# Adaptive-norm block of a Mamba-2 mixer, an MLP and a ternary feed-forward network: another order of the setup, the feed-forward programs written out for all eight batches, and output products in four banks

## What was changed

In the setup SyncE's semaphore increments at the start go to TensorE, ACT copies the 96 constant rows of both `cright` tiles, and two transfers write the other rows out of a small tile; GpSimd did this before in the mixer's block. The second normalisation's power and its application are done in the setup, and the modulation rows are finished and stored in the mixer's block. ACT scales `wout`, and the first block's gates are applied slice by slice. In the MLP, ACT instead of GpSimd rounds `m2`, ahead of its first eviction, VectorE makes the rest of it right after, and the flag is summed within the last block. In the feed-forward stage all engines' programs are written out for the eight batch rows, except TensorE's branch for inexact weights; each chunk's output product has a bank of its own, and the products of the first two chunks over the first six slices of the hidden tile come before those over the last two.

```diff
@@ -118,7 +118,7 @@
             yield (u, "g", m)
         yield from ((u, "h1", m) for m in range(KF))
         yield from ((u, "h2", m) for m in range(KF))
-        yield from ((u, "o", j) for j in range(NC // 2))
+        yield from ((u, "o", c) for c in range(NC))
 
 
...
@@ -491,7 +488,6 @@
 
         @block.sync
         def _(sp):
-            start(sp, counts)
             w_mod = g["wmod"].rearrange("(k p) n -> p k n", p=P)
...
-            sp.wait_ge(s_modrow, 3)
-            sp.dma_start(mod_d, mod[:].rearrange("b i j d -> b (i j d)")).then_inc(s_store, 16)
-            sp.wait_ge(s_vec, 16 * vecs)
-            sp.wait_ge(s_store, 16)
+            sp.wait_ge(s_made, 2)
+            for r in range(2):
+                sp.dma_start(cright[r][99:LEFT, :, :], crow[99:LEFT, :].unsqueeze(1).to_broadcast([LEFT - 99, NH, P]))\
+                    .then_inc(s_right, 16)
 
         @block.scalar
         def _(act):
@@ -516,19 +512,20 @@
                     act.dma_start(dst, src).then_inc(s_vec, 16)
             act.wait_ge(s_ct, 16)
             nc.scalar.activation(ct[:], ct[:], ACT.Silu).then_inc(s_silu, 1)
+            act.wait_ge(s_made, 1)
+            nc.scalar.activation(cright[0][0:96, :, :], sel[:].unsqueeze(2).to_broadcast([96, NH, P]), ACT.Copy)
             act_normalise(act, 0, 0)
-            act.wait_ge(s_vec, 16 * vecs)
-            nc.scalar.activation(nega[:], nega[:], ACT.Exp).then_inc(s_a, 1)
-            act.wait_ge(s_mod, 1)
-            nc.scalar.activation(mod[:], mp[:], ACT.Copy).then_inc(s_modrow, 1)
-            act.wait_ge(s_modrow, 1)
-            nc.scalar.activation(mag[:], mod[:, :, 2, :], ACT.Abs, scale=2.0).then_inc(s_mag, 1)
+            nc.scalar.activation(cright[1][0:96, :, :], sel[:].unsqueeze(2).to_broadcast([96, NH, P]), ACT.Copy)
             for k in range(KD):
                 act.wait_ge(s_stage[k], 16)
                 nc.scalar.activation(win[0][:, k, :], stage[:, k, :], ACT.Copy).then_inc(s_high, 1)
+            act_normalise(act, 0, 1)
+            act.wait_ge(s_mod, 1)
+            nc.scalar.activation(mod[:], mp[:], ACT.Copy).then_inc(s_modrow, 1)
 
         @block.tensor
         def _(pe):
+            start(pe, counts)
             pe.wait_ge(s_ctb, 1)
             pe.wait_ge(s_wm[0], 16)
             for k in range(KD):
...
@@ -561,49 +558,46 @@
             layer_norms(0, 1)
             layer_norms(0, 2)
             layer_norms(0, 3)
-            dve.wait_ge(s_modrow, 1)
-            dve.tensor_scalar(mod[:, :, 1, :], mod[:, :, 1, :], 1.0, None, ALU.add).then_inc(s_modrow, 1)
-            dve.tensor_scalar(sign[:], mod[:, :, 2, :], 0.0, 0.5, ALU.is_ge, ALU.subtract).then_inc(s_sign, 1)
-            dve.wait_ge(s_sign, 1)
-            dve.wait_ge(s_mag, 1)
-            dve.scalar_tensor_tensor(out=mod[:, :, 2, :], in0=mag[:], scalar=0.5, in1=sign[:], op0=ALU.max,
-                                     op1=ALU.mult).then_inc(s_modrow, 1)
-            dve.wait_ge(s_a, 1)
-            dve.tensor_scalar(nega[:], nega[:], -1.0, None, ALU.mult)
             for k in range(KD):
                 dve.wait_ge(s_high, k + 1)
                 dve.tensor_tensor(win[1][:, k, :], stage[:, k, :], win[0][:, k, :].bitcast(F32), ALU.subtract)
 
         @block.gpsimd
         def _(pool):
-            pool.memset(ident[:], 0.0)
-            pool.memset(tri[:], 1.0)
-            pool.memset(sel[:], 0.0)
+            done = [0]
+
+            def in_turn(ins):
+                done[0] += 1
+                ins.then_inc(s_turn, 1)
+                pool.wait_ge(s_turn, done[0])
+
+            in_turn(pool.memset(sel[:], 0.0))
+            for j in range(3):
+                in_turn(pool.affine_select(out=sel[:], in_=sel[:], compare_op=ALU.not_equal, fill=-1.0, base=-NH * j,
+                                           pattern=[[-1, NH]], channel_multiplier=1))
+            pool.sem_inc(s_made, 1)
+            v = crow[96:LEFT, :]
+            in_turn(pool.memset(v, 0.0))
+            in_turn(pool.affine_select(out=v, in_=v, compare_op=ALU.is_ge, fill=NEVER, base=(LEFT - 96 - 4) * STRIP,
+                                       pattern=[[1, P]], channel_multiplier=-STRIP))
+            pool.sem_inc(s_made, 1)
+            in_turn(pool.memset(ident[:], 0.0))
+            in_turn(pool.affine_select(out=ident[:], in_=ident[:], compare_op=ALU.not_equal, fill=1.0, base=0,
+                                       pattern=[[-1, P]], channel_multiplier=1))
+            in_turn(pool.memset(tri[:], 1.0))
+            in_turn(pool.affine_select(out=tri[:], in_=tri[:], compare_op=ALU.is_ge, fill=0.0, base=0,
+                                       pattern=[[1, P]], channel_multiplier=-1))
+            pool_power(pool, 1)
             for j in range(2):
-                last = pool.memset(cleft[j][:], 1.0)
-            last.then_inc(s_made, 1)
-            pool.wait_ge(s_made, 1)
-            pool.affine_select(out=ident[:], in_=ident[:], compare_op=ALU.not_equal, fill=1.0, base=0,
-                               pattern=[[-1, P]], channel_multiplier=1)
-            pool.affine_select(out=tri[:], in_=tri[:], compare_op=ALU.is_ge, fill=0.0, base=0,
-                               pattern=[[1, P]], channel_multiplier=-1).then_inc(s_made, 1)
-            pool.wait_ge(s_made, 2)
-            for j in range(2):
+                in_turn(pool.memset(cleft[j][:], 1.0))
                 v = cleft[j][96:LEFT, :, :]
-                last = pool.affine_select(out=v, in_=v, compare_op=ALU.is_ge, fill=0.0,
-                                          base=(LEFT - 96 - 4) * STRIP, pattern=[[0, NC], [1, P]],
-                                          channel_multiplier=-STRIP)
-            last.then_inc(s_made, 1)
-            pool.wait_ge(s_made, 3)
-            for j in range(3):
-                pool.affine_select(out=sel[:], in_=sel[:], compare_op=ALU.not_equal, fill=-1.0, base=-NH * j,
-                                   pattern=[[-1, NH]], channel_multiplier=1).then_inc(s_made, 1)
-                pool.wait_ge(s_made, 4 + j)
+                in_turn(pool.affine_select(out=v, in_=v, compare_op=ALU.is_ge, fill=0.0,
+                                           base=(LEFT - 96 - 4) * STRIP, pattern=[[0, NC], [1, P]],
+                                           channel_multiplier=-STRIP))
             pool.sem_inc(s_fill, 1)
-            pool.tensor_scalar(pick[:].rearrange("k q (h d) -> k (q h) d", d=HD),
-                               sel[:].unsqueeze(2).to_broadcast([96, NH, HD]), -1.0, 0.0, ALU.mult, ALU.add).then_inc(s_made, 1)
-            pool.wait_ge(s_made, 7)
-            pool_power(pool, 1)
+            in_turn(pool.tensor_scalar(pick[:].rearrange("k q (h d) -> k (q h) d", d=HD),
+                                       sel[:].unsqueeze(2).to_broadcast([96, NH, HD]), -1.0, 0.0, ALU.mult, ALU.add))
+            pool_power(pool, 2)
 
     dabs = sb("dabs", [P, P])
...
+                if j == 1:
+                    sp.wait_ge(s_store, 16)
                 load(j + 1)
                 if j == 0:
+                    sp.wait_ge(s_modrow, 3)
+                    sp.dma_start(mod_d, mod[:].rearrange("b i j d -> b (i j d)")).then_inc(s_store, 16)
+                    sp.wait_ge(s_right, 32)
                     decay_left(0)
-                    sp.wait_ge(s_right, 2)
                     decay_right(0)
             for i in blocks:
...
+            def first_gates():
+                for m in range(XM):
+                    act.wait_ge(c_conv.sem, c_conv.at(0, m + 1))
+                    ins = nc.scalar.activation(xc[0][:, m, :], xc[0][:, m, :], ACT.Silu)
+                ins.then_inc(c_xc.sem, 1)
+                released(act, ("in", 0, QI - 1))
+                nc.scalar.activation(sz[0][:], sz[0][:], ACT.Silu).then_inc(s_z, 1)
+
...
-            normalise(0, 1)
+            def small_weights():
+                nc.scalar.activation(nega[:], nega[:], ACT.Exp).then_inc(s_a, 1)
+                act.wait_ge(s_wout, 16)
+                for f in range(QI):
+                    nc.scalar.activation(wout[:, f, :], wout[:, f, :], ACT.Copy, scale=rmsw[:, f:f + 1])
+                act.wait_ge(s_a, 1)
+                nc.scalar.activation(nega[:], nega[:], ACT.Copy, scale=-1.0).then_inc(s_a, 1)
+
+            act.wait_ge(s_vec, 16 * vecs)
             for S in range(FIRST, LAST):
                 q, i = divmod(S, NG)
...
                     if n == SOFTPLUS_AT:
                         softplus(j)
+                    if S == FIRST + SOFTPLUS_AT:
+                        small_weights()
                     if n in EVAC_AT:
                         conv_in(j, EVAC_AT.index(n))
...
+                if q == 0:
+                    pool.wait_ge(s_z, 1)
                 pool.tensor_tensor(yg[:], yg[:], sz[q // NC % 2][:, :, tokens(q)], ALU.mult).then_inc(c_yg.sem, 1)
 
-            pool_power(pool, 2)
-            for r in range(2):
-                pool.sem_inc(s_fill, 1)
```

(159 more changed lines are left out.)

46 lines of the change are left out of this document (2 added, 44 removed).

## The program it belongs to

```python
x = L0_attn_x                                  # (8, 1024, 256), float32
mod = (silu(c) @ wmod).reshape(8, 6, 1, 256)   # sa, ca, ga, sb, cb, gb
ga, gb = (2*(g >= 0) - 1) * maximum(abs(g), 0.25)
h = layernorm(x) * (1 + ca) + sa
x = x + ga * attn(h)
h = layernorm(x) * (1 + cb) + sb
x = x + gb * ffn(h)

def attn(x):                                   # Mamba-2 mixer, then an MLP
    zxbcdt = layernorm(x, ln_w, ln_b) @ in_proj_w        # z 512, xBC 768, dt 32
    dt = softplus(dt + dt_bias); A = -exp(A_log)
    xBC = silu(causal_conv1d(xBC, conv_w, conv_b))       # 4 taps
    y = ssd_scan(xh, dt, Bm, Cm, A) + D_skip * xh        # 32 heads of 16, state 128
    y = y * silu(z)
    y = y * rsqrt(mean(y**2) + 1e-5) * rms_w
    out = y @ out_proj_w + x
    h = layernorm(out, ln_w, ln_b)
    return relu(h @ mlp_w1 + mlp_b1) @ mlp_w2 + mlp_b2 + out

def ffn(x):                                    # ternary weights, scales per output
    h = silu((x @ w1.T) * s1) * ((x @ w2.T) * s2)        # 256 -> 1024
    h = gelu((h @ h1.T) * sh1)                           # 1024 -> 1024
    h = gelu((h @ h2.T) * sh2)                           # 1024 -> 1024
    return (h @ w3.T) * s3                               # 1024 -> 256
```

## The kernel as it stood

| | |
|---|---|
| time before, median of 3 runs | 2955.95 us (2952.26 to 2956.8) |
| profiled execution | 2960.77 us, span 2959.1 us, mean granted clock 0.972 |
| busy over the span | PE 93%, VectorE 60%, ACT 47%, GpSimd 22% |
| TensorE busy, 1580 us to the end | 1340.57 of 1380 us, granted clock 1.00 |
| TensorE busy, 0 to 40 us | 15.79 of 40 us |
| VectorE busy, 40 to 74 us | 33.02 of 34 us |
| first transposes of the mixer; first decay product | start at 32.25 us; at 79.78 us |
| last VectorE sum of the MLP; first product of the feed-forward stage | starts at 1574.96 us; at 1579.94 us |

### Profiler output for the unedited kernel

The page is one execution under the profiler, slowest core; times in us unless marked ns, Lnnn a source line. Parts: engine busy times, 40 slices in busy tenths (PEclk is TensorE's granted clock), DMA queues, the critical chain, the costliest instruction groups (busy, mean ns, idle before and its releaser), DMA issues. The chain is left out here.

```text
span 2959.1 us, 46148 instructions
## 1 busy us (share of the span) xinstructions
PE 2753.9 (93%) x17002; PEld 2071.6 (70%) x17002; DVE 1786.3 (60%) x3230; ACT 1394.1 (47%) x2405; POOL 637.6 (22%) x718
## 2 busy tenths in 40 slices
PE   4899999999999897999999999999999999999999
PEld 2455555555555554888887878878787877878787
DVE  6898999999999986677764333233333323333332
ACT  3877777777777774566553222222222222222221
POOL 4122222222222223000001222222222212222221
PEclk7899999999999999999999999999999999999999
DMA  2111010101010110532221000000000000000000
GB/s 66 33 44 37 22 38 29 38 23 38 22 38 22 38 38 31 169 139 66 69 66 31 15 17 15 1 17 15 17 15 17 15 1 17 15 17 15 17 15 8
DMA packets 103993, 99.46 MB, mean 34 GB/s; under 512 B 35800, under 2 KB 98520, under 8 KB 103008
## 3 DMA queue, kind: packets, MB, share of 16 engines
q1 hardware_dynamic: 102176, 96.36, 10.5%
q10 hardware_dynamic: 1600, 0.04, 0.0%
HBM read 68.00 MB, written 37.80 MB: 36 GB/s over the span
## 5 line engine op out<-in xcount | busy, mean ns | idle before, releaser
L1706 PE MATMUL fbank<-hid,fw 128*128 128x512 f32 x4096 | 962.3, 395 | 0.0
L1706 PEld LDWEIGHTS fbank<-hid,fw 128*128 128x128 f32 x4096 | 765.4, 187 | 187.7
L1849 DVE TENSOR_TENSOR hid<-fhf,hid 128x512 fp32r<-128x512 f32 x384 | 264.7, 689 | 703.9 <-POOL hid L1809 703.9
L1809 POOL TENSOR_SCALAR hid<-fhf 128x512 fp32r<-128x512 f32 x384 | 269.3, 701 | 1070.8 <-ACT fhf L1783 762.3
L1212 DVE SCALAR_TENSOR_TENSOR mh<-mh,gm 128x1024 f32<-128x1024 f32 x256 | 353.6, 1387 | 0.0
L918 ACT ACTIVATE mh<-ebank 128x512 f32<-128x512 f32 x512 | 294.2, 596 | 104.4 <-PE ebank L765 102.0
L1783 ACT ACTIVATE fhf<-fbank,sh2c 128x512 f32<-128x512 f32 x128 | 88.0, 687 | 382.6 <-PE fbank L1706 382.6
L765 PE MATMUL ebank<-cright,cleft 102*128 102x512 bf16 x512 | 210.6, 412 | 58.6 <-ACT mh L918 53.5
L778 PE MATMUL yin<-mh,xpad 128*32 128x128 f32 x4096 | 228.1, 297 | 30.3 <-DVE mh L1212 30.3
L752 PE MATMUL ebank<-ah,win 128*128 128x512 f32 x640 | 247.7, 430 | 5.2 <-ACT cin L951 5.2
L1783 ACT ACTIVATE fhf<-fbank,sh1c 128x512 f32<-128x512 f32 x128 | 87.9, 687 | 320.9 <-PE fbank L1706 320.7
(11 more groups left out here) (194 smaller groups left out, 4295.5 us busy)
## 6 DMA issues: line engine op xcount, KB each, us to landing
tok<-in_x SPq DMA_DIRECT2D x24, 512.0 KB, 4.9
tok<-x_d SPq DMA_DIRECT2D x17, 512.0 KB, 3.9
h_d<-in_h SPq DMA_DIRECT2D x16, 512.0 KB, 5.2
o_d<-tok SPq DMA_DIRECT2D x16, 512.0 KB, 2.9
fw<-h_d SPq DMA_DIRECT2D x2, 4096.0 KB, 15.3
out_x<-tok SPq DMA_DIRECT2D x16, 512.0 KB, 3.3
tok<-o_d SPq DMA_DIRECT2D x8, 512.0 KB, 3.9
mx<-in_x SPq DMA_DIRECT2D x8, 512.0 KB, 4.7
```

What stands on the lines that cost most here:

```text
L1706: mm = pe.matmul(bank[banks.slot(key)][:], w[:, k, m * P:(m + 1) * P].bitcast(dt), h[:, k, :].bitcast(dt), start=(k + n == 0), stop=(k == ...
L1809: pool.tensor_scalar(hid[i % 2][0][:, m, :], hf[j % 3][:], 1.0, 0.0, ALU.mult, ALU.add)\
L1849: dve.tensor_tensor(hid[i % 2][1][:, m, :], hf[j % 3][:], hid[i % 2][0][:, m, :].bitcast(F32), ALU.subtract).then_inc(c_lo.sem, 1)
```

## Expected

The prediction took the feed-forward stage as bound by TensorE at full clock and VectorE as busy throughout the mixer. Its sum, -20 - 11.5 - 19 - 0.7 + 4 = -47, gave 2909 us; it forecast 2908, range 2898 to 2922.

## Measured

New time over old: 0.9844, so faster.

| | before | after |
|---|---|---|
| time, median | 2954.72 us (4 runs, 2952.26 to 2956.8) | 2908.05 us (4 runs, 2902.6 to 2915.63) |
| ratio to before | | 0.9844, 95% interval 0.9819 to 0.987 |
| profiled execution, and its span | 2960.77, 2959.1 us | 2915.63, 2913.7 us |
| first transposes of the mixer | 32.25 us | 25.73 us |
| first transposes of xc (the first chunk) | 78.24 us | 59.16 us |

All marks but the first two rows and the ratio are start times in the two traces. So of the 45.4 us between the spans 32.0 lie in the feed-forward stage, and 19.1 were gained by the first chunk; the stages between gave back 5.7.

The account below looks back on a forecast made before the run.

Parts of the forecast that it names:

- Setup: Setup and first mixer block: earlier first transposes and a faster VectorE chain, 19 us in all, kept through the mixer.
- 9.5 us to the first transposes: Setup: earlier loads and the second normalisation's power run inside the block bring the first transposes near 22.5 instead of 32.25.
- the freed VectorE chain: First mixer block: without GpSimd's cright work, chain and taps gain some 10 us more, of which added ACT work takes 1.
- the 2.8 us for loads issued sooner: Setup: with SyncE's semaphore increments moved to TensorE, the whole chain starts about 2.8 us sooner.
- Loop ends: Feed-forward stage: TensorE idles 20.3 us at seven loop ends; straight code has no jump back, so 20 us come off.
- Output products: Feed-forward stage: 24 matmuls run before the hidden tile's last halves are needed, taking 11.5 of 11.9 us of waits off.
- 4 us lost at the start: MLP start: ACT waits for m2 and rounds it before its first eviction; evictions begin some 4 us later and TensorE follows.
- 0.7 won at the end: MLP end: the earlier flag sum saves about 0.7 us.
- The strongest way to a slower time: Straight code, eight times as long, fetched late: about 20 stalls of 3.1 us, 62 us, ending near 2971; slower given 0.03.

## Looking back

### Why the total came out as forecast, and which steps did not

The kernel went from 2954.72 to 2908.05 us, 47 us less, for two causes. The feed-forward stage, bound by TensorE, went from 1379.2 to 1347.1 us: TensorE no longer stalls at the loop ends while its code is loaded again, and the new order of the output products hides the waits for the last halves of the hidden tile. And the first chunk of the mixer starts at 59.16 us instead of 78.24, since the second normalisation no longer waits for the end of the setup, and GpSimd's long work on `cright` no longer holds VectorE up. The forecast of 2908 us met the measured 2908.05, yet several of its terms were off and made up for each other.

**Setup: the total right, its parts not.** The forecast gave 9.5 us to the first transposes and some 10, less 1 for ACT's added work, to the freed VectorE chain; it summed these to 19. The first was 6.5 (32.25 to 25.73 us), since one step failed: the 2.8 us for loads issued sooner. TensorE's 48 increments run until about 8.1 us, where SyncE's whole series had been done before 3.6, and the first statistics, which wait for one of them, started at 8.01 us against 8.15. A further 1.8 us lies open there: the normalised tile was finished at 23.94 us, and the transposes waited for the end of the setup's block, behind ACT's copy of the modulation rows.

The second part was 12.6 us: 46.0 us from the first transposes to those of xc before, 33.4 after. GpSimd's copies and fills of `cright` had held up VectorE: four stretches of its chain on 128x128 tiles took 2.95, 2.88, 3.14 and 4.45 us beside them, and 0.23, 0.29, 0.23 and 0.95 without them. That is 11.7 of the 12.6 us, and the first three of them ended each time about 0.1 us after a GpSimd instruction. No run moved this work alone, so the split rests on the traces. The Trainium skill's page "SBUF — State Buffer", under "Who interferes with whom", has VectorE and GpSimd share a pair of ports that one of them holds for a whole instruction; the 2.95 against 0.23 us agree with it.

With the new setup put alone into the kernel before, the first chunk's transposes came at 59.27 us and the mixer's last residual 15.8 us earlier. In the four traces with the new setup the last residual starts at 1156.1 to 1162.2 us, in the four with the old one at 1168.7 to 1179.7, so most of the shift is kept through the mixer. The 3 us that the traces show as lost on the way (1099.8 us before from the xc transposes to the last residual, 1102.8 after) are within what the same mixer code varies: with the setup of before, four traces have 1090.3 to 1101.6 us, with the new one 1097 to 1102.9.

**Loop ends: right in sign, wrong in mechanism and size.** The forecast laid the 20.3 us of issue waits to the jump back and took them all off. Each jump back was there in the kernel before with only 48 idle instructions added at the head of TensorE's program, and that kernel had no issue waits, loaded 63 instruction packets of 16 KB fewer (94 against 157), and shortened the stage by 12.8 us to 1366.4. So the stalls hang on where the loop's code comes to lie: in one place it is fetched again at each turn, in the other it stays loaded. The change moved 48 increments to TensorE for another purpose and thereby removed the stalls on its own; writing the programs out would have removed them too: done alone in the kernel before, it left no issue wait and a stage of 1364.2 us. With the loops kept, the otherwise changed kernel took 1352.5 us in the stage against 1347.1 with everything written out. That leaves 5.4 us for writing out, which in the times alone isn't resolved (ratios to before 0.9862 and 0.9844 with overlapping intervals). The Trainium skill's page "Runtime: NRT & Kernel Launch", under "Instruction fetch mechanics", says that instructions are refilled in blocks of 16 KiB and that a taken branch to a target outside the current window of two such blocks stalls on a fetch. The size of the packets and the kernel before agree with it. The kernel with 48 idle instructions does not: its loop, for which the kernel before loaded some 9 packets a turn, went through its turns with 7 packets in all from 1600 us on and without an issue wait. So a jump back over more than two blocks found its target still loaded, and the measurement decides. Why 48 instructions tip it, a boundary between blocks or another limit, was not tried.

**What the forecast left out: the gate wait.** While TensorE stalled at a loop end, VectorE's late start went unseen. Without the stall it shows: TensorE waits 8.3 us in all, 7 times, for VectorE's gated product, because VectorE first waits for the new gb (40.5 us in 8 waits). With the gb product moved behind the first layer, this wait vanished and the stage shortened by 7.8 us, to 1339.3. This is what came back of the 20 us.

**Output products: right mechanism, term too small.** The forecast had 11.5 us from the 11.9 us of waits for the hidden halves. The new order alone, in the kernel before, took all those waits away and 13.8 us off the stage; with the loops kept in both and no fetch stalls, it is 1366.4 against 1352.5, 13.9 us. The stretch of one block's output products also got shorter outside the wait.

**MLP: the start right, the end not.** The forecast had 4 us lost at the start and 0.7 won at the end. The MLP from its first product to its last sum took 392.8 us before and 396.5 after; three traces with the new MLP have 395.0 to 397.2, five with the old 392.4 to 393.8, so about 3 us are lost. ACT rounds m2 before it evicts, TensorE's three banks fill, and it pauses for 1.84 us. What the forecast did not name: from 1174.7 to 1178.2 us, just behind the pause, the granted clock was 0.54, mostly the lower of the two levels (1.2 GHz), where before it was 1.00 from 1186.5 to 1190 us. The second layer's first product came 17.61 us after the first layer's, against 13.15. From the last sum to the feed-forward stage's first product it went from 4.98 to 4.44 us; with the new setup but the old flag sum it was 4.56, so the earlier flag sum itself is worth 0.1 us at most. TensorE's wait of 3.3 us for that sum is gone, but its wait for the increments that open the next stage is 6.4 us, against 3.0 with the old sum. So the 0.7 of the forecast did not come.

**The sum,** from one trace of each kernel. In the stage, 32.0 us: 12.8 from the code's new place, 13.9 from the output order, 5.4 from writing out. With 19.1 up to the first chunk, less 5.7 between (3.0 in the mixer, 3.7 in the MLP, less 0.4 and 0.5 at the two stage changes, to a tenth by rounding), this makes the 45.4 us of the two profiled spans. Two traces of the same code of the stage, with the new setup alone and with the 48 instructions alone, differ by 0.9 us (1367.3 and 1366.4), so each of these terms is good to about 1 us. The forecast had 31.5 in the stage: its 20 for the loops stand for 18.2, its 11.5 for 13.9.

The strongest way to a slower time, straight code fetched late, did not occur: the written-out programs loaded 50 packets in the stage with no issue wait of TensorE.

### What to carry to other kernels

When a wait in a trace is to be removed, look at the engines behind it for what would end next. At a loop end, VectorE's wait for a small transfer was hidden by a stall and cost 8 us once the stall was gone; asking for the data later in the program gave it back. An issue wait at each turn of a loop, with instruction packets that recur, should first be tried with a few idle instructions ahead of the loop, and a gain after an edit elsewhere should be checked against it: it can be the place of the code. Moving start-up work to an engine that looks idle helps only if that engine does it as fast: here the 48 increments took 7.2 us on TensorE, against at most 2.8 on SyncE.

### What the runs showed of the hardware

- Forty-eight idle instructions ahead of a loop changed TensorE's instruction loads from 71 packets to 7 in the stage, and its issue waits from 20.3 us to none.
- VectorE's steps on 128x128 tiles of 0.23 to 0.29 us took 2.88 to 3.14 us beside GpSimd's copy, fill and select on `cright`, until the GpSimd instruction was over. A reciprocal between them took 0.95 us in both kernels.
- A series of semaphore increments runs at a different pace on the two engines: on TensorE 48 of them spread over 0.9 to 8.1 us, some 0.15 us each, while SyncE's were over before its first load at 3.63 us, less than 0.06 each (2.8 us for the same 48).
- Executions of one kernel differ more than the profile of one shows: the kernel before took 2950.31 to 2966.03 us in ten runs on one chip, with mean granted clocks of 0.975 and 0.967 at the two ends. Terms of a few microseconds were therefore read from stages of the traces, not from the medians.
